# Result rows of the last expert stage in two planes, by lower and higher expert index

### What does this kernel compute?

```python
x = x + L0_xattn(layernorm(x), ctx, bias)      # 16 heads, 77 keys
x = x + L0_ffn(layernorm(x))                   # 8 experts, top 2, SiLU
x = x + L1_xattn(layernorm(x), ctx)            # 16 heads, and a parallel feed-forward
x = x + L1_ffn(layernorm(x))                   # 8 experts, top 2, GELU:
    scores = xf @ Wr + br
    _, top_idx = top_k(scores, 2)
    router_weights = softmax(where(mask, scores, -inf))
    h = gelu(einsum('td,edp->etp', xf, W1) + b1[:, None, :])
    y = einsum('etp,epd->etd', h, W2) + b2[:, None, :]
    out = einsum('te,etd->td', router_weights, y)
```

### What was edited?

`ys[1]` no longer holds the two results of a token side by side but in two planes of 1 MB: the result of the lower expert index in rows 0 to T-1, that of the higher in rows T to 2T-1. For this, VectorE compares the two indices of every token (`turn`), computes the two places from that (`result_rows`, in place of a copy of `dest`), and after the schedule swaps the two gates of the tokens concerned; it also counts the real jobs of all experts but the last (`need_lo`). SyncE loads the lower plane in four pieces of 256 KB once those jobs' scatters have landed, and the higher plane in eight pieces of 128 KB once all have. The combination at the end is split likewise: VectorE runs all eight first halves, then all eight second halves; TensorE issues the products of `x` and the lower plane first, in place of ten `keep_busy` products, and those of the higher plane afterwards.

```diff
@@ sync, expert stage @@
-                        sp.wait_ge(m["gates"], m.count("gates", 6))
+                        sp.wait_ge(m["gates"], m.count("gates", (6, 9)[l]))
...
+                if l == 1:
+                    lower = [sp.value_load(need_lo[0:1, at(r)], min_val=80, max_val=512) for r in range(YB)]
+                    for r in range(YB):
+                        sp.wait_ge(sentb[r], lower[r])
+                    for b in range(NBATCH):
+                        sp.dma_start(ylast[:, 0, b * TPB:(b + 1) * TPB, :].rearrange("p t d -> p (t d)"), ylo_v[b]).then_inc(pro1[f"ylo{b}"], 16)
                 for r in range(YB):
                     sp.wait_ge(sentb[r], landed[r])
...
             for n in range(NT // 2):
-                sp.dma_start(ylast[n].rearrange("p t k d -> p (t k d)"), ylast_v[n // 2, n % 2]).then_inc(xs_in[n], 16)
+                sp.dma_start(ylast[:, 1, 2 * n:2 * n + 2, :].rearrange("p t d -> p (t d)"), yhi_v[n // 2, n % 2]).then_inc(pro1[f"yhi{n}"], 16)
@@ gpsimd, once, after tile 12 of the first attention @@
+                pool.iota(planei[:, :, :].rearrange("p (b t) k -> p b t k", b=NBATCH), [[SEQ, NBATCH], [1, TPB], [T, 2]], base=0, channel_multiplier=TPB).then_inc(const, 1)
+                pool.wait_ge(const, NCONST + 1)
+                pool.tensor_copy(plane[:, :, :], planei[:, :, :]).then_inc(const, 1)
@@ vector, second attention, per tile @@
+            def turn(t):
+                dve.tensor_tensor(turned[:, t:t + 1], topi[t % 2][:, 0:1], topi[t % 2][:, 1:2], ALU.is_gt).then_inc(A[1]["turn"], 1)
+            def result_rows(t):
...
+                dve.wait_ge(A[1]["turn"], A[1].count("turn", t + 1))
+                dve.scalar_tensor_tensor(pay[t % PB][:, :, D:ROW].bitcast(I32), swing[:, :].unsqueeze(2), turned[:, t:t + 1],
+                                         plane[:, t, :].unsqueeze(2), ALU.mult, ALU.add)
...
-                    dve.tensor_copy(pay[t % PB][:, :, D:ROW].bitcast(I32), dest[:, t, :].unsqueeze(2))
@@ vector, schedule @@
+                if l == 1:
+                    dve.tensor_tensor(real[:, :], jidx_all[:, :], cum[:, E - 2:E - 1].to_broadcast([1, NJR]), ALU.is_lt).then_inc(m["gates"], 1)
...
+                    dve.reduce_sum(need_n[:, :], real[:, :].rearrange("a (u k) -> a k u", k=YB), AX).then_inc(m["gates"], 1)
...
+                    dve.scalar_tensor_tensor(need_lo[:, :], need_n[:, :], 16.0, need_base[:, 1, :], ALU.mult, ALU.add).then_inc(m["gates"], 1)
...
+                    dve.tensor_tensor(gtmp[:, 1, :], gate[:, 1, :], gate[:, 0, :], ALU.subtract).then_inc(m["gates"], 1)
...
+                    dve.tensor_tensor(gtmp[:, 0, :], gtmp[:, 1, :], turned[:, :], ALU.mult).then_inc(m["gates"], 1)
...
+                    dve.tensor_tensor(gate[:, 0, :], gate[:, 0, :], gtmp[:, 0, :], ALU.add)
+                    dve.tensor_tensor(gate[:, 1, :], gate[:, 1, :], gtmp[:, 0, :], ALU.subtract).then_inc(m["gates"], 1)
@@ vector, end @@
             for n in range(NT // 2):
                 t = 2 * n
-                dve.wait_ge(xs_in[n], 16 * (2 * ring_uses(n, XB) + 1))
-                y0, y1 = ylast[n][:, 0, 0, :], ylast[n][:, 0, 1, :]
-                dve.scalar_tensor_tensor(y0, y0, gate[:, 0, t:t + 1], x[:, t, :], ALU.mult, ALU.add).then_inc(m["fin0"], 1)
+                dve.wait_ge(pro1[f"ylo{t // TPB}"], pro1.count(f"ylo{t // TPB}", 16))
+                dve.scalar_tensor_tensor(ylast[:, 0, t, :], ylast[:, 0, t, :], gate[:, 0, t:t + 1], x[:, t, :], ALU.mult, ALU.add).then_inc(m["fin0"], 1)
+            for n in range(NT // 2):
+                t = 2 * n
                 dve.wait_ge(m["fin0"], m.count("fin0", n + 1))
-                dve.scalar_tensor_tensor(x[:, t, :], y1, gate[:, 1, t:t + 1], y0, ALU.mult, ALU.add).then_inc(m["fin"], 1)
+                dve.wait_ge(pro1[f"yhi{n}"], pro1.count(f"yhi{n}", 16))
+                dve.scalar_tensor_tensor(x[:, t, :], ylast[:, 1, t, :], gate[:, 1, t:t + 1], ylast[:, 0, t, :], ALU.mult, ALU.add).then_inc(m["fin"], 1)
@@ tensor, end @@
-            keep_busy(10, MA)
-            pe.wait_ge(M[1]["y"], M[1].count("y", NJ))
             pe.wait_ge(pro1["diag"], pro1.count("diag", NT))
             for n in range(NT // 2):
-                pe.wait_ge(xs_in[n], 16 * (2 * ring_uses(n, XB) + 1))
-                mm(MIX[n], ident[:, :], x[:, 2 * n + 1, :], start=True, stop=False)
-                mm(MIX[n], diag[:, n, 0, :], ylast[n][:, 1, 0, :], start=False, stop=False)
-                mm(MIX[n], diag[:, n, 1, :], ylast[n][:, 1, 1, :], start=False, stop=True).then_inc(pro1["mix"], 1)
+                t = 2 * n + 1
+                if n == 6:
+                    pe.wait_ge(M[1]["y"], M[1].count("y", NJ))
+                mm(MIX[n], ident[:, :], x[:, t, :], start=True, stop=False)
+                pe.wait_ge(pro1[f"ylo{t // TPB}"], pro1.count(f"ylo{t // TPB}", 16))
+                mm(MIX[n], diag[:, n, 0, :], ylast[:, 0, t, :], start=False, stop=False)
+            for n in range(NT // 2):
+                pe.wait_ge(pro1[f"yhi{n}"], pro1.count(f"yhi{n}", 16))
+                mm(MIX[n], diag[:, n, 1, :], ylast[:, 1, 2 * n + 1, :], start=False, stop=True).then_inc(pro1["mix"], 1)
```

More of the change, by code:

```diff
@@ L128, in bass_xattn_moe_two_layers @@
         keys1 = sb("keys1", [P, NBATCH, HK])
-        ylast = [keys1[:, :, :].rearrange("p b k -> p (b k)")[:, n * 4 * D:(n + 1) * 4 * D]
-                 .rearrange("p (t k d) -> p t k d", k=2, d=D) for n in range(NT // 2)]
+        ylast = keys1[:, :, :].rearrange("p b k -> p (b k)")[:, 0:2 * NT * D].rearrange("p (k t d) -> p k t d", k=2, d=D)
         pp = sb("pp", [P, 4, HKP])
@@ L143, in bass_xattn_moe_two_layers @@
         dest = sb("dest", [P, NT, 2], I32)
+        planei = b1T[:, :, :].bitcast(I32).rearrange("p e k -> p (e k)")[:, 0:2 * NT].rearrange("p (t k) -> p t k", k=2)
+        plane = sb("plane", [P, NT, 2])
+        swing = sb("swing", [P, 2])
+        turned = sb("turned", [P, NT])
         jidx_all = sb("jidx", [1, NJR])
@@ L240, in bass_xattn_moe_two_layers @@
         need = [sb("need0", [1, YB], I32), sb("need1", [1, YB], I32)]
+        need_lo = sb("need_lo", [1, YB], I32)
         xs = [sb(f"xs{i}", [P, ROW]) for i in range(XB)]
@@ L261, in bass_xattn_moe_two_layers @@
         y_v = ys[0].rearrange("(b p t k) d -> b t p (k d)", p=P, t=TPB, k=2)
-        ylast_v = ys[1].rearrange("(b p n t k) d -> b n p (t k d)", p=P, t=2, n=TPB // 2, k=2)
+        ylo_v = ys[1][0:T, :].rearrange("(b p t) d -> b p (t d)", p=P, t=TPB)
+        yhi_v = ys[1][T:2 * T, :].rearrange("(b p n t) d -> b n p (t d)", p=P, t=2, n=TPB // 2)
         class Stage:
@@ L284, in bass_xattn_moe_two_layers @@
         ONLY0 = ["q", "qb", "qsq", "qss", "qsm", "qr", "qn", "hi", "lo", "Tq", "qT", "on", "To", "oT", "Wo", "mark", "xb"]
-        ONLY1 = ["c1", "comb", "ffg", "th", "gg", "ffh", "fo", "den", "norm", "scr"]
+        ONLY1 = ["c1", "comb", "ffg", "th", "gg", "ffh", "fo", "den", "norm", "scr", "turn"]
         MOE = ["Tx", "xsT", "up", "act1", "hT", "down", "y", "back"]
@@ L297, in bass_xattn_moe_two_layers @@
         PRO1 = ["fv", "foldT", "fT", "vals1", "b1T", "b1Ts", "diag", "mix", "mixed"]
+        PRO1 += [f"ylo{b}" for b in range(NBATCH)] + [f"yhi{n}" for n in range(NT // 2)]
         STATS = ["bnA", "mvA", "veA", "rsA"]
@@ L472, in _ @@
             pool.iota(dest[:, :, :].rearrange("p (b t) k -> p b (t k)", b=NBATCH), [[2 * SEQ, NBATCH], [1, 2 * TPB]], base=0, channel_multiplier=2 * TPB)
+            pool.memset(swing[:, 0:1], float(T))
+            pool.memset(swing[:, 1:2], -float(T))
             pool.iota(jidxi[:, :], [[1, NJR]], base=0, channel_multiplier=0).then_inc(const, 1)
@@ L498, in _, with result_planes @@
             pool.wait_ge(const, NCONST)
+            def result_planes():
+                pool.iota(planei[:, :, :].rearrange("p (b t) k -> p b t k", b=NBATCH), [[SEQ, NBATCH], [1, TPB], [T, 2]], base=0, channel_multiplier=TPB).then_inc(const, 1)
+                pool.wait_ge(const, NCONST + 1)
+                pool.tensor_copy(plane[:, :, :], planei[:, :, :]).then_inc(const, 1)
             def context_root_and_bias():
@@ L615, in _ @@
                         context_root_and_bias()
+                    if l == 0 and i == 12:
+                        result_planes()
                 moe(l)
@@ L813, in moe @@
                         if j == 2:
-                            act.wait_ge(m["gates"], m.count("gates", 3))
+                            act.wait_ge(m["gates"], m.count("gates", 12))
                         act.activation(diag[:, n, k, :], ident[:, :], ACT.Copy, scale=gate[:, k, 2 * n + 1:2 * n + 2]).then_inc(pro1["diag"], 1)
@@ L1189, in payload @@
                                   mvD[s][:, 0:1], rsD[:, t:t + 1], ALU.subtract, ALU.mult).then_inc(a["xnD"], 1)
+            def turn(t):
+                dve.tensor_tensor(turned[:, t:t + 1], topi[t % 2][:, 0:1], topi[t % 2][:, 1:2], ALU.is_gt).then_inc(A[1]["turn"], 1)
+            def result_rows(t):
```

(37 more changed lines are left out.)

### What did one profiled run look like?

How to read it: one execution, slowest core, us unless ns; L and a number is a source line. 1 busy time by engine, 2 the same in 40 slices (tenths; PEclk the granted TensorE clock), 3 DMA queues, 4 the chain that set the end, 5 groups by cost and what they waited for, 6 DMA issues and landing times.

```text
span 493.7 us, 11437 instructions
## 1 busy us (share of the span) xinstructions
PE 460.6 (93%) x3345; PEld 394.6 (80%) x3345; DVE 366.2 (74%) x1224; ACT 233.3 (47%) x578; POOL 298.7 (61%) x378
## 2 busy tenths in 40 slices
PE   6569999999998799999789999999999789999996
PEld 6458888889986467766568889888898789999995
DVE  7786898989986334343578999999999756767654
ACT  3226766666654655555524352443525116544431
POOL 7534677878855347777533576767776433576661
PEclk9678999999999899999989999999999979999999
DMA  7229999910000123321561311000000012322107
GB/s 219 27 55 380 338 337 339 361 46 23 24 23 21 54 61 98 92 62 44 171 184 54 106 34 33 28 16 13 23 11 21 25 44 65 89 83 67 38 30 255
DMA packets 48974, 49.31 MB, mean 100 GB/s; under 512 B 12701, under 2 KB 34680, under 8 KB 48915
## 3 DMA queue, kind: packets, MB, share of 16 engines
q1 hardware_dynamic: 43419, 39.73, 25.9%
q0 software_dynamic: 4544, 8.44, 5.3%
q10 hardware_dynamic: 952, 0.43, 0.4%
HBM read 20.97 MB, written 28.35 MB: 100 GB/s over the span
## 4 chain that ended last, share of the span: by engine, by line
PE 79%; DVE 8%; ACT 4%; DMA 3%; issue 3%; POOL 2%; SPq 1%; POOLq 0%; DVEq 0%; ACTq 0%
PE ps L1893 8%; PE ps L1699 8%; PE ps L1874 7%; PE ps L1826 7%; PE ps L1802 5%; PE ps L1880 5%; PE ps L1595 4%; PE ps L1778 3%; PE ps L1816 3%; PE ps L1828 3%; PE ps L1514 2%; PE ps L1598 2%; POOL ys L606 2%; PE ps L1672 2%; PE ps L1904 2%
## 5 line engine op out<-in xcount | busy, mean ns | idle before, releaser
L606 POOL DMA_INDIRECT ys<-ysbs,backs x78 | 77.0, 987 | 53.1 <-issue 22.3
L568 POOL TENSOR_TENSOR pp<-pp,rden 128x1232 f32<-128x1232 f32 x15 | 33.8, 2250 | 33.5 <-DVE x L1271 28.9
L549 POOL TENSOR_TENSOR qr<-qsm,mhalf 128x16 f32<-128x16 f32 x16 | 47.3, 2957 | 7.2 <-DVE qsm L990 7.1
L1454 DVE TENSOR_TENSOR big<-big,ps 128x256 f32<-128x256 f32 x39 | 16.4, 421 | 45.9 <-ACT big L823 45.9
L542 POOL DMA_INDIRECT rows<-pays,slots x32 | 33.2, 1038 | 24.1 <-DVE slots L1112 13.4
L577 POOL DMA_INDIRECT rows<-pays,slots x32 | 32.8, 1025 | 20.2 <-DVE slots L1293 10.0
L828 ACT ACTIVATE big<-big 128x512 f32<-128x512 f32 x39 | 24.6, 630 | 38.4 <-PE ps L1893 31.4
L1874 PE MATMUL ps<-region_b,xsT 128*128 x78 | 41.4, 613 | 0.0
L1880 PE MATMUL ps<-xsT,wups 128*128 128x128 f32 x312 | 41.3, 275 | 0.0
L1893 PE MATMUL ps<-w2b,big 128*128 x312 | 41.1, 275 | 0.0
L1459 DVE TENSOR_TENSOR big<-ps,b1T 128x512 f32<-128x512 f32 x39 | 27.0, 692 | 19.0 <-PE ps L1880 18.8
(11 more groups left out here) (314 smaller groups left out, 1265.6 us busy)
## 6 DMA issues: line engine op xcount, KB each, us to landing
rows<-empty SPq DMA_DIRECT2D x68, 258.0 KB, 4.5
xs<-rows SPq DMA_DIRECT2D x78, 64.5 KB, 1.8
region_b<-in_L_ffn_W_dram SPq DMA_DIRECT2D x2, 1024.0 KB, 9.7
yb_all<-ys SPq DMA_DIRECT2D x16, 128.0 KB, 2.4
region_a<-in_L_ffn_W_dram SPq DMA_DIRECT2D x8, 256.0 KB, 4.1
w2b<-in_L_ffn_W_dram SPq DMA_DIRECT2D x8, 256.0 KB, 4.5
keys<-ys SPq DMA_DIRECT2D x8, 256.0 KB, 5.9
ys<-ysbs,backs POOLq DMA_INDIRECT x78
```

Of the source, the lines that this page charges most:

```text
L549: pool.tensor_tensor(qr[s], qsm[s], mhalf[:, 0:H], ALU.pow).then_inc(a["qr"], 1)
L568: pool.tensor_tensor(p3, p3, rden[s].unsqueeze(2).to_broadcast([P, H, KEYS]), ALU.mult).then_inc(a["norm"], 1)
L606: pool.indirect_dma_start(ys[l][:, :], bass.IndirectOffsetOnAxis(backs[:, j % XB:j % XB + 1], 0), ysb[j % YB], None, bounds_check=2 * T - ...
```

### How fast was the old version?

| | before |
|---|---|
| time, median of 3 runs | 496.84 us (494.89 to 501.49) |
| profiled execution: time, span | 495.7 us, 493.7 us |
| mean granted TensorE clock | 0.969 |
| PE busy | 460.6 us (93%) |
| DVE busy | 366.2 us (74%) |
| POOL busy | 298.7 us (61%) |
| chain that ended last, by engine | PE 79%, DVE 8%, ACT 4%, DMA 3%, issue 3% |
| load of `ys[1]` | 8 pieces of 256 KB, median 5.9 us from issue to landing |

### Faster or slower?

Change in run time: -0.45%.

| | before | after |
|---|---|---|
| time, median of 13 runs each | 495.61 us (493.0 to 501.49) | 493.07 us (491.45 to 495.14) |
| ratio after to before | | 0.9955, 95% interval 0.9937 to 0.9973 |
| profiled execution: span | 493.7 us | 492.5 us |

The change makes the kernel faster by 0.45%: 0.0045 x 495.61 = 2.2 us, with an interval of 1.3 to 3.1 us. The ratio leaves out the two slow runs of the kernel before (500.89 and 501.49 us), so it is a little less than that of the medians in the table, which lie 2.5 us apart.

The account below looks back on a forecast made before the run. TensorE was taken to bound nearly all of the span, and transfers the last 13 us. Saving 3.1 us at the end and paying 0.4 us in the drain gave about -2.7 us: 494.0 us, range 490.5 to 497.5.

Parts of the forecast that it names:

- That the transfers set the last 13 us, and that the early load shortens them by 3.1 us: End of the kernel: moving 1 MB of the 2 MB ahead ends the span near 490.6 instead of 493.7, saving 3.1 us.
- Stores 0.6 us apart, in proportion to the bytes: Final stores: 256 KB instead of 384 KB moved per output piece, so spacing falls from 0.92 to 0.6 us.
- The first store goes out no earlier, because VectorE has eight first halves to do: End of the kernel: VectorE runs eight first halves of 0.35 us until about 484.2, so stores begin no earlier.
- Per-tile extras hidden in the steady part, 0.4 us in the drain: Second attention: perhaps 0.15 us a tile, hidden by VectorE's 5.3 us idle over 16 tiles; 0.4 us charged after the last tiles.
- The schedule's extra operations cost nothing: Schedule: seven extra operations, some 1.3 us, delay VectorE's weight copies at 401.70, but warming products hold TensorE until 404.2; cost nothing.
- The way to the other side: Second attention: VectorE loses 0.35 us per tile beyond its slack, 5.6 us against 3.1 saved, giving 499.5 us; no separate chance.

### Why was the prediction right?

Forecast were 494.0 us, 2.7 us less than before: 3.1 us saved at the end, 0.4 us paid for extra work. The kernel took 493.07 us, by the ratio of the runs 2.2 us less than before. The main cause is the megabyte taken out of the end. With the lower plane loaded early but the arithmetic left as it was, the time from the first late load to the end was 10.89 us. With the same extra operations and no early load it was 13.25 us when eight late loads carried both results side by side, and 12.79 us when both planes were loaded late in twelve loads. So 1.9 to 2.4 us come from the early load alone. Doing the first half of the arithmetic ahead brings another 0.74 us, to 10.15 us.

- **That the transfers set the last 13 us, and that the early load shortens them by 3.1 us**: right in size; two traces of the kernel before have 13.12 and 12.85 us, the changed kernel 10.15. The transfers set only the first part of them: in the kernel before the chain waits for loads until 7.6 us after the first one's issue, and the last four pieces then follow TensorE's three products, about 0.7 us a piece.
- **Stores 0.6 us apart, in proportion to the bytes**: mis-sized, and not in proportion. They go out 0.48 us apart (eight in 3.79 us), as fast as SyncE issues the eight late loads (3.65 us): issuing sets their pace, not bytes. The gain per store was larger than forecast.
- **The first store goes out no earlier, because VectorE has eight first halves to do**: half right. It went out 0.5 us later relative to the loads, 4.50 us against 3.96, and the engine that held it back was TensorE with its sixteen first products (of `x` and of the lower plane), not VectorE: with these products taken piece by piece it went out after 3.74 us. This cancelled most of the gain by the faster stores. That the sum of the two came out within 0.3 us of the forecast is luck.
- **Per-tile extras hidden in the steady part, 0.4 us in the drain**: the first half was right but for one tile; that the amount of the second came out is luck, as its place was wrong. The second attention with its drain lengthened by 0.37 us: about 0.1 us over the first four tiles, 0.18 us at one middle tile, where TensorE waited for GpSimd and GpSimd for VectorE, and 0.06 us in the drain. All other middle tiles kept their 8.82 us.
- **The schedule's extra operations cost nothing, since TensorE is kept in warming products (products without use) until 404.2 us anyway**: this step failed. The operations themselves are hidden, but in all six kernels with the extra operations the second row load of the stage landed 1.8 to 2.2 us after the first, against 0.9 and 1.0 us in the two traces without. The warming products, too, ended earlier: they took 7.07 us in the changed kernel and 8.47 us before, since the full clock came back to them sooner. So TensorE waits 1.6 us, runs at half clock for a while, and the stage is 0.39 us longer. With the extra operations alone in the old kernel that stage took 87.05 us, as in the changed one (87.00). That the extra operations must cost this is not shown: with both planes loaded late the row load was as late, but the warming products took 8.20 us, TensorE waited 0.58 us, its clock did not fall, and the stage took 86.32 us, less than before (86.47 and 86.75). Why the load lands late was not settled: its issue follows the first by 1.13 us in both kernels, and it then takes 2.65 us instead of 1.79. Why the clock came back sooner was not settled either.
- **The way to the other side, VectorE out of slack at 0.35 us a tile (499.5 us; its terms give 499.3)**: did not happen. A place cost VectorE 0.21 us a tile more, but TensorE set the pace of the tiles.

The Trainium skill, "DMA: Bandwidth & Descriptors", section "Rules for kernel authors", advises to issue a transfer early, compute, and wait on it late; the 12.79 us with the lower plane loaded late against 10.89 us with it loaded early agree.

### What carries over to other kernels?

When a final gather waits for the last producer, sort its input by who produces it, so that all but the last producer's part can be loaded while the last still works. Then look at what the freed time runs into: here the pace of issuing small stores, and TensorE's order, took over from the bytes. And when warming products are taken out, see that useful work stands in their place for the whole wait.

### What was not expected of the hardware?

With TensorE finishing each piece before the next in the changed kernel, it waited 1.90 us for the first higher piece, after two stretches of 2 us in which it had been busy without a gap. Half clock followed: the granted clock read 0.71, then 0.50 over the next stretches of 2 us, and the end was 1.1 us longer (11.67 against 10.55 us) than with ten products that do nothing useful. The sixteen first products of the change therefore do two things, and only one of them is arithmetic.

The same 48 warming products at the head of the last stage took 8.47 and 8.44 us in the two traces of the kernel before, and 7.01 to 8.20 us in the six others, as the granted clock rose from 0.50 to 1.00 later or sooner. What ran behind them depended on it: where they ended early, TensorE waited 1.50 to 1.92 us and then ran at 0.50.

A few small VectorE operations can go with a later DMA: seven operations of 0.15 to 0.22 us in the schedule, with those per tile, came with a second row load that landed 0.8 to 1.2 us later after the last scores (11.3 to 11.7 us against 10.5) in six traces of six. Shown is that it goes with the bookkeeping, the extra operations that compute the places and counts; by which path is open.
